# Keys and values projected for all tokens with seven block products for eight, in place of scores and output taken from x itself

**Profiler page.** One profiled execution on the slowest core, in us unless ns is written; L12 is line 12 of the kernel. 1 busy time (PEld: TensorE's weight loads), 2 busy tenths in 40 slices (PEclk: granted clock), 3 DMA queues, 4 the chain that ended last, 5 costly groups with the idle time before them and its releaser, 6 DMA issues.

```text
span 670.3 us, 6934 instructions; the slowest of 8 cores (661.8 to 670.3 us)
## 1 busy us (share of the span) xinstructions
PE 648.5 (97%) x2805; PEld 524.8 (78%) x2805; DVE 357.2 (53%) x446; ACT 230.4 (34%) x285; POOL 71.9 (11%) x46
## 2 busy tenths in 40 slices
PE   7989979999999999999999979999999999999997
PEld 4768767788888877788888858888888888888886
DVE  5993774686455654234324999624635222255632
ACT  3333255766253551131112655222423222143110
POOL 3432433000100000000000554000000000000000
PEclk8989988999999999999999989999999999999999
DMA  7966669222446861423217713833144322231513
GB/s 225 327 200 196 189 207 320 101 63 64 130 153 224 270 228 63 135 86 96 92 63 211 229 63 103 181 103 103 50 99 134 108 96 95 94 95 45 175 67 122
DMA packets 25823, 93.91 MB, mean 140 GB/s; under 512 B 3136, under 2 KB 3264, under 8 KB 23232
## 3 DMA queue, kind: packets, MB, share of 16 engines
q1 hardware_dynamic: 25504, 92.43, 43.8%
q0 software_dynamic: 288, 1.05, 0.6%
HBM read 89.27 MB, written 4.19 MB: 139 GB/s over the span
## 4 chain that ended last, share of the span: by engine, by line
PE 88%; DVE 8%; issue 2%; DMA 1%; ACT 1%; SPq 0%; DVEq 0%
PE psum L539 29%; PE psum L540 28%; PE psum L541 28%; DVE lo L784 3%; DVE p_lo L919 1%; DVE s_raw L914 1%; DMA raw<-wq_u 1%; DVE res L928 1%; PE psum L572 1%; DVE moments L795 1%; PE psum L682 1%; PE psum L633 1%; DVE bk_wide L1084 0%; DVE q_raw L852 0%; ACT hi L409 0%
## 5 line engine op out<-in xcount | busy, mean ns | idle before, releaser
L409 ACT ACTIVATE hi<-raw 128x1024 fp32r<-128x1024 f32 x86 | 88.5, 1055 | 191.7 <-PE psum L541 149.1
L784 DVE TENSOR_TENSOR lo<-raw,hi 128x1024 fp32r<-128x1024 f32 x86 | 116.4, 1375 | 68.8 <-ACT hi L409 68.6
L539 PE MATMUL psum<-p_hi,hi 128*128 128x512 f32 x256 | 100.3, 392 | 4.0 <-DVE res L928 2.1
L539 PE MATMUL psum<-g_hi,hi 128*128 128x512 f32 x256 | 100.2, 391 | 0.0
L541 PE MATMUL psum<-p_hi,lo 128*128 128x512 f32 x256 | 100.1, 391 | 0.0
L540 PE MATMUL psum<-p_lo,hi 128*128 128x512 f32 x256 | 100.1, 391 | 0.0
L541 PE MATMUL psum<-g_hi,lo 128*128 128x512 f32 x256 | 99.7, 389 | 0.0
L540 PE MATMUL psum<-g_lo,hi 128*128 128x512 f32 x256 | 99.6, 389 | 0.0
L781 DVE SCALAR_TENSOR_TENSOR lo<-raw,neg_mean,hi 128x1024 fp32r<-128x1024 f32 x32 | 45.9, 1439 | 75.2 <-ACT hi L407 75.2
L407 ACT ACTIVATE hi<-raw,neg_mean 128x1024 fp32r<-128x1024 f32 x32 | 36.6, 1148 | 92.7 <-PE psum L541 92.7
L539 PE MATMUL psum<-hi 128*128 128x512 f32 x128 | 54.6, 426 | 12.8 <-DVE lo L784 9.5
(11 more groups left out here) (164 smaller groups left out, 885.2 us busy)
## 6 DMA issues: line engine op xcount, KB each, us to landing
raw<-xT_u SPq DMA_DIRECT2D x32, 512.0 KB, 4.5
raw<-x SPq DMA_DIRECT2D x32, 512.0 KB, 4.3
rows<-x SPq DMA_DIRECT2D x8, 1024.0 KB, 10.6
s_raw<-x SPq DMA_DIRECT2D x8, 1024.0 KB, 6.9
raw<-xq_u SPq DMA_DIRECT2D x15, 512.0 KB, 5.6
wk_raw<-wkT SPq DMA_DIRECT2D x4, 1024.0 KB, 8.7
raw<-a_u SPq DMA_DIRECT2D x8, 512.0 KB, 6.7
raw<-b_u SPq DMA_DIRECT2D x8, 512.0 KB, 3.9
```

The source lines that it names most:

```text
L409: nc.scalar.activation(target, raw_of(n), ACT.Copy).then_inc(s_hi, 1)
L539: pe.matmul(psum[:, bank, :], sh, mh, start=first, stop=False)
L784: nc.vector.tensor_tensor(low, raw_of(n), high.bitcast(F32), ALU.subtract).then_inc(s_lo, 1)
```

**Old kernel.**

| | before |
|---|---|
| time, median of 2 runs | 672.49 us (671.96 to 673.03) |
| profiled execution, its own time | 672.03 us |
| span of its slowest core (cores 661.8 to 670.3) | 670.3 us |
| PE (TensorE) busy | 648.5 us, 97%, 2805 matmuls |
| PEld (weight loads) busy | 524.8 us, 78% |
| DVE (VectorE) busy | 357.2 us, 53% |
| ACT (ScalarE) busy | 230.4 us, 34% |
| POOL (GpSimd) busy | 71.9 us, 11% |
| DMA | 93.91 MB, mean 140 GB/s |
| chain that ended last | PE 88%, DVE 8%, issue 2% |

**Computes.**

```python
xn = layernorm(x)                                   # (2, 2048, 2048)
q, k, v = split(xn @ Wqkv + bqkv)                   # Wqkv (2048, 1536)
attn = softmax(q @ k.T / sqrt(512))
y1 = attn @ v @ Wo + bo                             # Wo (512, 2048)
scores = (xn @ Wq_w.T) @ keys.T                     # router, 64 experts
gate = softmax over the 16 largest scores, else 0
y2 = ((xn @ A_w.T) * gate per expert) @ B_w.T * 2   # A_w (512, 2048)
out = x + y1 + y2
```

**Patch.** Keys and values of all 2048 tokens are now formed. For each of two pairs of token blocks (n), the projection to keys and values is a product of 2 x 2 blocks by 2 x 2 blocks (halves of C, halves of the 512 key and value columns, blocks of 512 tokens), taken by seven products of sums and differences of blocks (the passes p2 to p4). The sums of blocks of x and of the weights are made on GpSimd and VectorE in float32 before they are split in hi and lo; the results are gathered from PSUM by ScalarE and VectorE into `k_raw` and `v_raw`, those of the first pair are stored to DRAM and loaded again. A step of a pass is 12 matmuls of 512 columns for the keys and 24 of 256 columns for the values; there are 56 steps. Scores are then 64 products of the keys with the queries, and the output 64 products of the values with the probabilities. The ring of split tiles has 6 places in place of 4. The row statistics use one buffer `rows` that is loaded again for each of the 16 tiles. Adapters follow the scores, and B and Wo are summed in the same PSUM banks.

```diff
+RAW, RING = 4, 6
 WARM = 9
+PASSES = ("p2", "p1", "p7", "p5", "p6", "p3", "p4")
...
-    for i in range(CT // 2):
-        UNITS += [("xq", i), ("wq", i)]
-    for i in range(CT // 2):
-        UNITS += [("xz", i), ("a", i)]
-    for chunk in range(CT // 4):
-        UNITS += [("wk", chunk, pair) for pair in range(DT // 2)]
-    for k in range(KT):
-        UNITS += [("s", k, h) for h in range(2)]
-    UNITS += [("b", oc, pair) for oc in range(FILL) for pair in range(2)]
-    for h in range(2):
-        UNITS += [("p", h, k) for k in range(KT)]
-        UNITS += [("v", h, i) for i in range(HC // 2)]
-    UNITS += [("b", oc, pair) for oc in range(FILL, OC) for pair in range(2)]
-    UNITS += [("wo", oc, pair) for oc in range(OC) for pair in range(2)]
...
+    for n in range(2):
+        for p in PASSES:
+            for j in range(NJ):
+                if n == 0 and p in ("p2", "p1"):
+                    UNITS.append(("wq", j + (NJ if p == "p2" else 0)))
+                UNITS += [("x", n, p, j), ("w", n, p, j)]
+    UNITS += [("k", u) for u in range(KT // 2)]
+    for i in range(NU):
+        UNITS += [("a", i), ("xz", i)]
+    UNITS += [("v", u) for u in range(KT // 2)]
+    for oc in range(2):
+        UNITS += [("b", oc, pair) for pair in range(2)]
+    for oc in range(2):
+        UNITS += [("wo", oc, pair) for pair in range(2)]
+    for oc in range(2, OC):
+        UNITS += [("b", oc, pair) for pair in range(2)] + [("wo", oc, pair) for pair in range(2)]
...
+        def group(n, p):
+            return 0 if p == "p2" else (0 if p in ("p1", "p5", "p3") else 1) ^ n
...
+        X_OF = {"p2": XB, "p1": XA, "p7": XB, "p5": XA, "p6": XA, "p3": XC, "p4": XA}
+        W_OF = {"p2": WB, "p1": WA, "p7": WB, "p5": WC, "p6": WA, "p3": WC, "p4": WB}
...
+            def combine(target, left_, right, op, done):
+                nc.gpsimd.tensor_tensor(target, left_, right, op).then_inc(done, 1)
...
+                    combine(wc[:, j, :], wb[:, j, :], wc[:, j, :], ALU.add, s_s1)
+                    pool.wait_ge(s_x[XB[n]][j], 16 * X_LOAD[n, "B12"])
+                    pool.wait_ge(s_x[XC[n]][j], 16 * X_LOAD[n, "B22"])
+                    pool.wait_ge(s_t1, NJ * n + j + 1)
+                    combine(xb[:, j, :], xc[:, j, :], xb[:, j, :], ALU.subtract, s_t3)
+                if n == 0:
+                    pool.wait_ge(s_wqacc, 2 * NJ)
+                    nc.gpsimd.tensor_tensor(wq_acc[:, 0:W], wq_acc[:, 0:W], wq_acc[:, W:], ALU.add).then_inc(s_wqacc, 1)
+                for j in range(NJ):
+                    pool.wait_ge(s_s1, NJ * n + j + 1)
+                    pool.wait_ge(s_s3, NJ * n + j + 1)
+                    taken(pool, "w", n, "p1", j)
+                    combine(wa[:, j, :], wc[:, j, :], wa[:, j, :], ALU.subtract, s_s2)
+                    if n == 0:
+                        sum_keys(2, j, wc)
+                for j in range(NJ):
+                    taken(pool, "x", n, "p5", j)
+                    combine(xa[:, j, :], xc[:, j, :], xa[:, j, :], ALU.subtract, s_t2)
+                    taken(pool, "w", n, "p5", j)
+                    pool.wait_ge(s_w[WB[n]][j], 16 * W_LOAD[n, "A12r"])
+                    pool.wait_ge(s_s2, NJ * n + j + 1)
+                    if n == 0:
+                        pool.wait_ge(s_kvacc, 2 * (2 * NJ + j + 1))
+                    combine(wc[:, j, :], wb[:, j, :], wa[:, j, :], ALU.subtract, s_s4)
+                for j in range(NJ):
+                    taken(pool, "x", n, "p6", j)
+                    pool.wait_ge(s_x[XB[n]][j], 16 * X_LOAD[n, "B21r"])
+                    pool.wait_ge(s_t2, NJ * n + j + 1)
+                    combine(xa[:, j, :], xb[:, j, :], xa[:, j, :], ALU.subtract, s_t4)
...
+                m, h = {"p2": (0, 0), "p1": (1, 0), "p7": (0, 1), "p5": (1, 1)}[p]
...
+                nc.scalar.activation(quarter(m, h, part), products(n, p, part), ACT.Copy,
+                                     scale=-1.0 if p == "p7" else 1.0).then_inc(s_ca, 1)
...
+            def pass_step(n, p, j):
+                nx = NUMBER["x", n, p, j]
+                bank = 4 * group(n, p)
+                begins, ends = p in ("p2", "p1", "p7") and j == 0, j == NJ - 1
+                pe.wait_ge(s_lo, nx + 2)
+                if j == 0 and (n, p) in BEFORE:
+                    pass_read(pe, *BEFORE[n, p], 0)
+                if j == 0 and (n, p) == (0, "p7"):
+                    pe.wait_ge(s_qev, 1)
+                if j == 0 and (n, p) == (1, "p2"):
+                    pe.wait_ge(s_negq, 1)
+                    pe.wait_ge(s_bc, 1)
+                if j == 0 and (n, p) == (1, "p7"):
+                    pe.wait_ge(s_negk, 1)
+                    pe.wait_ge(s_wv, 1)
+                for a in range(2):
+                    for d in range(2):
+                        mm = product(psum[:, bank + d, :], parts(nx + 1, slice(None), a, cols(d)),
+                                     parts(nx, slice(None), a), begins and a == 0, ends and a == 1, shared=True)
+                if ends:
+                    mm.then_inc(s_pk, 1)
+                if j == 0 and (n, p) in BEFORE:
+                    pass_read(pe, *BEFORE[n, p], 1)
+                if j == 0 and (n, p) == (0, "p7"):
+                    pe.wait_ge(s_qev, 2)
+                if j == 0 and (n, p) == (1, "p2"):
+                    pe.wait_ge(s_bc, 2)
+                for a in range(2):
+                    for t in range(4):
+                        target = psum[:, bank + 2 + t // 2, t % 2 * H:(t % 2 + 1) * H]
+                        mm = product(target, parts(nx, slice(None), a, cols(t)),
+                                     parts(nx + 1, slice(None), a, slice(H, W)),
+                                     begins and a == 0 and t % 2 == 0, ends and a == 1, shared=True)
...
+            def combine_step(n, j):
+                dve.wait_ge(s_x[XB[n]][j], 16 * X_LOAD[n, "B12"])
+                a, b = xs[:, XA[n], j, :], xs[:, XB[n], j, :]
+                nc.vector.tensor_tensor(a, b, a, ALU.subtract).then_inc(s_t1, 1)
+                dve.wait_ge(s_s1, NJ * n + j + 1)
+                a, b = ws[:, WA[n], j, :], ws[:, WB[n], j, :]
+                nc.vector.tensor_tensor(b, a, b, ALU.subtract).then_inc(s_s3, 1)
+            def take_pass(n, p, part):
+                joins = {"p1": ((0, 0, "p1"),), "p6": ((0, 1, "p7"), (1, 1, "p5")), "p3": ((0, 1, "p7"),),
+                         "p4": ((1, 0, "p1"),)}
+                if p not in joins:
+                    return
+                if part:
+                    used(dve, "w", n, p, NJ - 1)
+                else:
+                    dve.wait_ge(s_pk, PASS_AT[n, p] + 1)
+                for m, h, begun in joins[p]:
+                    dve.wait_ge(s_ca, CA[n, begun, part])
+                    if p == "p3":
+                        dve.wait_ge(s_cd, CD[n, "p6", part] - 1)
+                    target = quarter(m, h, part)
+                    nc.vector.tensor_tensor(target, products(n, p, part), target, ALU.add).then_inc(s_cd, 1)
...
+                            mm = product(psum[:, 4 + pos % 4, :], tuple(t[:, d, cols(i)] for t in keys_t),
+                                         (q_hi[:, d, :], q_lo[:, d, :]), d == 0, d == DT - 1)
...
+                            mm = product(psum[:, 4 + d, :], parts(n, slice(None), a, cols(d)),
+                                         (p_hi(pos), p_lo[:, low_at(pos), :]), pos == 0, pos == KT - 1)
...
-                        mm = product(s_bank(k), tile_of(n, a), (g_hi[:, ct, :], g_lo[:, ct, :]), ct == 0, ct == CT - 1)
...
-                        mm = product(bank, tile_of(n, ct), (p_hi[:, k, :], p_lo[:, k, :]), k == 0, k == KT - 1)
```

More of the change, by code:

```diff
@@ L27 @@
 W = 512
+H = W // 2
 CORES = 8
@@ L107, in layer, with key_tile @@
     N = len(UNITS)
-    def landed(n):
-        return sum(UNITS[m][0] != "wk" for m in range(n % RAW, n + 1, RAW))
+    RAW_UNITS = [u for u in UNITS if u[0] in ("wq", "a", "xz", "b", "wo")]
+    RAW_AT = {u: r for r, u in enumerate(RAW_UNITS)}
+    def key_tile(pos):
+        n, h, t = 1 - pos // 8, 1 - pos // 4 % 2, pos % 4
+        return 4 * (n + 2 * h) + t
+    XA, XB, XC = (0, 2), (1, 1), (2, 0)
+    WA, WB, WC = (0, 2), (1, 0), (2, 1)
+    X_LOAD = {(0, "B21"): 1, (0, "B12"): 2, (0, "B21r"): 3, (0, "B11"): 1, (0, "B22"): 1,
+              (1, "B21"): 4, (1, "B12"): 5, (1, "B21r"): 6, (1, "B11"): 2, (1, "B22"): 2}
@@ new lines, in layer @@
+    W_LOAD = {(0, "A12"): 1, (0, "A21"): 2, (0, "A12r"): 3, (0, "A22r"): 4, (0, "A11"): 1, (0, "A22"): 1,
+              (1, "A12"): 2, (1, "A21"): 3, (1, "A12r"): 4, (1, "A22r"): 5, (1, "A11"): 2, (1, "A22"): 5}
+    STATS_AT = {(0, "p1", 0): 0, (0, "p1", 2): 1, (0, "p7", 0): 2, (0, "p5", 0): 3,
[3 rows of a table added]
+    STEPS = [(n, p, j) for n in range(2) for p in PASSES for j in range(NJ)]
+    ROWS_AT = {STEPS[STEPS.index(step) + 1]: tile + 1 for step, tile in STATS_AT.items() if tile + 1 < KT}
+    DVE_TILES = (0, 1, 2, 3)
@@ L113, in layer @@
```

(207 more changed lines are left out.)

1302 lines of the change are left out of this document (667 added, 635 removed), and 3 rows, old and new, of the table STATS_AT.

**Estimate beforehand.** The prediction took TensorE to bound the kernel, so the count and time of products set the end. 672.5 - 31 (products) + 3 (small extra sums) + 6 (new waits) = 650 us, range 632 to 680.

**Outcome.** Run time went up by 9.4%.

The changed kernel takes 735.69 us (median of 11 runs, 734.41 to 748.76) against 673.39 us for the kernel before on the same chips (10 runs). The ratio is 1.094, 95% interval 1.090 to 1.099: slower by 9.4%, outside the forecast range of 632 to 680 us. In some executions a die ran at a lower granted clock and the time is longer; where an experiment's median holds such executions, the times of the others are given beside it.

A forecast was written before the change was run, and what follows sets the result against it.

The forecast's parts named there:

- small extra sums: Key column sums and a wide product with the queries, said to give back 3 us of the saved TensorE work.
- new waits: Allowance of 6 us for places where GpSimd, VectorE or DMA hardly keep up, as in the passes.
- The count of products: On TensorE, 864 fewer long products at 0.23 us and 1344 more short ones at 0.125 us: 31 us less work.
- the price of a split: On VectorE, 1375 ns each; two splits take 2.8 us against 5.8 us of TensorE work per pass step.
- hardly room: Said of steps where GpSimd combines two tiles (5.2 us) and where it sums adapters, values and probabilities together.
- The way to no gain: GpSimd and VectorE fall 1 us behind in each of 56 steps, the clock falls: near 695 us; slower had chance 0.15.

**Why the prediction was wrong.**

The forecast was 650 us, 3% faster: products 31 us shorter, 3 us given back by small extra sums, 6 us of new waits. The kernel took 735.7 us, 9.4% slower than the 673.4 us of the kernel before. **The main cause is that VectorE's splits and GpSimd's additions held each other up, for which the forecast's sum had no more than its 6 us of waits:** with GpSimd's additions cut to 8 columns up to the adapters, the kernel took 679.1 and 680.2 us, 56 us less.

**The count of products was right.** It said that 864 long products fewer and 1344 short ones more save 31 us, with 0.23 us for a long and 0.125 us for a short one. The short one measured 0.120 us at full clock. With three sources of waiting taken out together (GpSimd's additions in the passes cut to 8 columns, the row loads of the statistics left out, the maximum subtracted one unit earlier), the queries and passes took 370.7 us for 360 us of products, and the whole kernel 656.7 us, below the 673.2 us of the kernel before on the same chip. TensorE's arithmetic is not what made the change slow.

**The step that failed was the price of a split.** The forecast took 1375 ns from the profile before, found 2.8 us for the two splits of a pass step against 5.8 us of products, and concluded that VectorE keeps up; it allowed 6 us of new waits in all. 1375 ns was a mean over a kernel whose GpSimd was busy 11% of the time. Its splits by minimum, median and maximum:

```profile
L784 DVE TENSOR_TENSOR lo<-raw,hi x86: 1159/1219/3408, 11.5 to 646.7; 128x1024 fp32r<-128x1024 f32 x86
```

In the changed kernel GpSimd is busy 46%. Where it adds tiles without a pause, each split takes 3.42 us and one comes every 3.34 us, so a step takes 6.7 us of VectorE and no longer fits beside 5.6 us of products. With GpSimd's additions in the passes cut to 8 columns the splits of the passes took 1.16 to 1.24 us and the kernel 702.1 us, 34 us less; with those beside the scores and adapters cut as well, it took 679.1 and 680.2 us in its two runs at a clock of 0.96 or more, 56 us less. The measured rise was 62 us; against the 645 us that the change in products alone would have given (673 less 28), the loss was some 90 us. The gains overlap, so they don't divide the loss: no run took out all of the additions and the wait for rows together.

The Trainium skill, "SBUF — State Buffer", section "SBUF: two separate sides", says that VectorE and GpSimd share one pair of SBUF ports under an exclusive lock, which a VectorE instruction with two SBUF inputs needs against a GpSimd one that reads SBUF, and that the loser blocks until the other ends. The trace agrees: a split alone took 1.22 us, a GpSimd addition of that size in the kernel before 2.4 us at the least, and side by side a pair of them came every 3.34 us, a little under the sum of 3.6, while each split lasted until 1.1 us behind the end of the addition that it had started beside.

**A wait was overlooked.** The statistics' row tiles go through one buffer, and ScalarE, which also rounds every unit, stands in order before each load: 53.5 us in five waits between 188 and 284 us, up to 17.3 us each. With the loads of tiles 4 to 15 left out the kernel took 697.7 and 698.0 us in its two runs at a clock of 0.95 or more, 37 us less. That leaves out 12 MB of traffic too. With the same loads sent to DRAM, and nobody waiting, TensorE was busy 50 of 50 us from 200 to 250 us, against 41.3 us, and the cores with the highest clocks (0.912 to 0.923) took 701 to 711 us, where no core of the changed kernel took under 718 us. So the wait is the larger part; that whole kernel took 721.6 us or more at its low clocks, and how much of the 37 us is traffic stays open.

**The stage of the adapters was only said to have "hardly room", without a price.** There each pair of units (one of adapter weights, one of x) holds 6.4 us of products and took 12.6 us. ScalarE waits for VectorE's subtraction before it exponentiates, and only then rounds the next unit, so the two run in turn. With the subtraction one unit earlier a pair took 10.1 us and the kernel 724.9 us, 11 us less and not the 20 to 40 us expected, because the subtraction then ran beside GpSimd's addition and took 2.88 us in place of 0.68. With all of GpSimd's additions up to there cut instead, the pair took 9.8 us.

**The clock took its part.** Where TensorE had gaps its granted clock was lower: on a core that had 1.00 in its gapless stretches, 0.94 over the passes and 0.83 over the adapters, against 0.99 and 0.86 in the kernel with the three sources of waiting out. The slowest core showed 0.88 over the passes, but part of that was a clock of 0.81 from 350 to 450 us, where TensorE had no gap; why it was low there is not shown.

**The way to no gain was seen, but not its cause.** The forecast gave as its strongest rival that VectorE and GpSimd fall 1 us behind in each of the 56 steps of the passes and the clock falls with the gaps, 695 us. That names late feeding and the clock, but not that the two engines slow each other, nor the wait for rows, nor the adapters. Its own sum gives 644.5 + 56 = 700.5 us before any loss of clock. A slower kernel had been given a chance of 0.15.

**What to carry to other kernels.**

A mean duration taken from a kernel where the neighbour engine is quiet is no price for one where it is busy: look at the minimum and maximum of the group, and price VectorE's work with two SBUF inputs beside GpSimd's additions as the sum of both (here 3.34 us were measured for 1.22 and 2.4). When products are traded for sums of blocks, add up in each step what feeds TensorE (rounding, splits, sums, statistics), with the in-order waits of each engine, before the saved products are counted as time. Where two engines feed each other in turn, also ask beside which instruction of a third the moved one will land.

**What was not expected of the hardware.**

Two engines that alternate on whole tiles each look busy nearly all the time: VectorE 46.4 and GpSimd 49.6 of 50 us from 100 to 150 us, though a split alone takes 1.22 us. With GpSimd's additions in the passes cut, VectorE ran as many instructions in the same stretch (28, with 19 splits in place of 14) in 26.3 us. Busy time therefore includes the time in which an engine is held up.

Not every VectorE instruction is held up. One that adds the same 128 x 1024 floats with one operand in PSUM took 1.21 us in the midst of a GpSimd addition of two SBUF tiles (114.81 to 118.16 us), where the split behind it took 2.26 us:

```profile
115.86 1.21 DVE L1158 TENSOR_TENSOR v_raw<-psum,v_raw 128x1024 f32<-128x1024 f32 x1
116.99 2.26 DVE L1068 TENSOR_TENSOR lo<-xs,hi 128x1024 fp32r<-128x1024 f32 x1
```

Matmuls of 256 columns, each with its own load of 128 x 128 weights, kept a pace of 0.120 us although a load shows as some 0.19 us.
